# The last block of a graph and feed-forward kernel: gate products first, up products in two column groups, down products in three groups

## The chip, the cores and the metric

The kernel runs on one core of one Trainium2 chip. The metric is device microseconds (us) of one execution, as the median of several runs. A profile of one execution shows where the time lies on the engines: TensorE (PE, with its weight loads as PEld), VectorE (DVE), ScalarE (ACT), GpSimd (POOL) and SyncE (SP, which issues the loads and stores here).

## The reference, cut to what matters

```python
# 1250 nodes, 1024 features, float32
x = x + gnn(layernorm(x), edges, ...)          # graph attention over 20000 edges
xn = layernorm(x)
gate = fp4_linear(xn, w_gate)                  # 1024 -> 352
y    = fp4_linear(xn, w_up)                    # 1024 -> 352
h    = silu(gate) * y
x = x + fp4_linear(h, w_down)                  # 352 -> 1024
# fp4_linear(a, w): a and w are each rounded to a 4-bit grid with one scale per
# 16 elements of a row (scale = max|a| / 6), then multiplied
```

The change touches only the second half, from `gate` on. There the activations are rounded in the kernel: `h` (352 values per node, 22 groups of 16) must be complete within a group of 16 before that group is rounded.

## The kernel before

Nodes are worked in NB = 10 blocks of BN = 125 rows. After the graph part, the feed-forward part goes block by block, and each engine has its own program, written out by hand; semaphores order the engines among each other. One block b takes these steps:

- TensorE `gate_up(b)`: 8 row chunks of the turned input `xqT` times the weights `gu_sb`, alternating between gate (PSUM bank 5) and up (bank 6), 352 columns each. A float32 matmul stands as two passes in the profile, each with its own weight load, so these 16 matmuls are 32 rows of TensorE (line 1623). One semaphore, `gu_ready`, is raised behind the last of them.
- ScalarE `gate_silu(b)` reads the gate from bank 5 (line 733).
- VectorE `hidden(b)` multiplies it with the up product (line 1265) and calls `quantise`, ten more instructions on 352 columns (lines 873 to 886). In the middle of it ScalarE's `below_h(b)` (line 737) scales the same data, and VectorE waits for it.
- TensorE `turn_hq(b)` transposes the rounded `h_q` in three pieces of 128, 128 and 96 columns (line 1632) into bank 7, ScalarE `hqT_out(b)` copies them to `hqT` in two instructions (lines 741 and 743), and TensorE `down(b)` multiplies: two halves of 512 output columns, in banks 0 and 3, 3 matmuls (6 passes) each (line 1643).
- VectorE `second_residual(b)` adds each half to `x1` (line 1275), and SyncE stores the block in two DMAs, 112 rows and 13 rows (lines 483 and 484).

The blocks are interleaved on TensorE: `gate_up(b)` is issued first, then `turn_hq(b - 1)`, the transposes of the next block's input, and `down(b - 1)`. Behind the loop come `turn_hq(9)` and `down(9)` with nothing to interleave. TensorE, VectorE and ScalarE each take their own instructions in order.

Of the kernel before, what the change touches and what calls it, by code (L numbers as in the profile page):

```python
# [13 lines left out]
N, IN, HID, H, D = 1250, 1024, 256, 4, 64  # L14
E, INTER, FP4 = 20000, 352, 16
P = 128
NB = 10
BN = N // NB
# [26 lines left out]
XR_BANKS = (4, 2, 3)  # L45
UP_BANKS = ((5, 0), (6, 1), (5, 0), (3, 0)) + ((4, 4),) * (NB - 4)
DOWN_BANKS = (0, 3)
SPLIT = 112
QCOLS = (P, P, INTER - 2 * P)
MAGIC = 1.5 * 2.0 ** 22  # L50
# [31 lines left out]
def gnn_ffn(nc, x, xT, src, dst, rms, w_down, w_lr, att, w_up, f_gu, f_down, out, xl_table, gu_table, dn_table):  # L82
# [4 lines left out]
    with ctx:  # L87
# [78 lines left out]
        h_m = c1.take(INTER, parts=BN)  # L166
        h_q = c1.take(INTER, parts=BN)
        hqT = c1.take(3, BN)

# [229 lines left out]
        def _(sp):  # L401
# [75 lines left out]
            sp.dma_start(dn_sb[:, 0:2, :], dn_table[0:2 * P].rearrange("(c p) n -> p c n", p=P)).then_inc(weights_back, 16)  # L477
            sp.dma_start(dn_sb[0:QCOLS[2], 2, :], dn_table[2 * P:INTER]).then_inc(weights_back, 16)

            with sp.Fori(0, NB) as b:  # L480
                sp.wait_ge(out_ready, b + 1)
                one = x1[:, bass.ds(b, 1), :].rearrange("p a f -> p (a f)")
                sp.dma_start(out[bass.ds(b * BN, SPLIT), :], one[0:SPLIT]).then_inc(out_stored, 16)
                sp.dma_start(out[bass.ds(b * BN + SPLIT, BN - SPLIT), :], one[SPLIT:BN]).then_inc(out_stored, 16)
            sp.wait_ge(out_stored, 32 * NB)


        @block.gpsimd
# [39 lines left out]
        def _(act):  # L528
# [206 lines left out]
            def below_h(b):  # L735
                act.wait_ge(h_rounding_in, b + 1)
                nc.scalar.activation(h_w, h_v, ACT.Copy, scale=1.0 - 2.0 ** -24).then_inc(h_exact, 1)

            def hqT_out(b):
                act.wait_ge(hq_turned, b + 1)  # L740
                nc.scalar.activation(hqT[:, 0:2, :], bank[7][:, 0:2 * BN].rearrange("p (c n) -> p c n", c=2),
                                     ACT.Copy).then_inc(hq_copied, 1)
                nc.scalar.activation(hqT[0:QCOLS[2], 2, :], bank[7][0:QCOLS[2], 2 * BN:3 * BN],  # L743
                                     ACT.Copy).then_inc(hq_copied, 1)
# [11 lines left out]
            for b in range(NB):  # L756
                if b + 1 < NB:
                    below_x(b + 1)
                gate_silu(b)
                if b:  # L760
                    hqT_out(b - 1)
                below_h(b)
                if b + 1 < NB:
                    xqT_out(b + 1)
                if b + 2 < NB:
                    normalise(b + 2)
                if b + 5 < NB:
                    attended_out(b + 5)
            hqT_out(NB - 1)


        @block.vector
        def _(dve):
# [488 lines left out]
            def hidden(b):  # L1262
# [5 lines left out]
                    dve.wait_ge(hq_turned, b)  # L1268
                quantise(h_y, h_v, h_w, h_m, h_q, BN, INTER, h_rounding_in, h_exact, b + 1).then_inc(hq_ready, 1)

            def second_residual(b):
                for half in range(2):
                    dve.wait_ge(down_ready, 2 * b + half + 1)
                    row = x1[:, bass.ds(b, 1), half * 512:half * 512 + 512].rearrange("p a f -> p (a f)")
                    done = nc.vector.tensor_tensor(row, row, bank[DOWN_BANKS[half]][0:BN, :], ALU.add)
                done.then_inc(out_ready, 1)
# [29 lines left out]
            for b in range(NB):  # L1306
                if b and b + 1 < NB:
                    quantise_x(b + 1)
                if b + 3 < NB:
                    first_residual(b + 3, 0)  # L1310
                    half_statistics(b + 3, 0)
                hidden(b)
                if b + 3 < NB:
                    first_residual(b + 3, 1)
                    half_statistics(b + 3, 1)
                    variance(b + 3)
                if b:
                    second_residual(b - 1)
                if b + 3 < NB:
                    normaliser(b + 3)  # L1320
            second_residual(NB - 1)


        @block.tensor
        def _(pe):
# [290 lines left out]
            def gate_up(b):  # L1616
# [7 lines left out]
                                  start=(k == 0), stop=(k == KC - 1))  # L1624
                last.then_inc(gu_ready, 1)

            def turn_hq(b):
                pe.wait_ge(hq_ready, b + 1)

                pe.wait_ge(attended_copied, min(b + 6, NB))  # L1630
                for k in range(3):
                    last = nc.tensor.transpose(bank[7][0:QCOLS[k], k * BN:(k + 1) * BN], h_q[:, k * P:k * P + QCOLS[k]],
                                               ident[0:BN, 0:BN])
                last.then_inc(hq_turned, 1)

            def down(b):
                pe.wait_ge(hq_copied, 2 * b + 2)
                if not isinstance(b, int) or b:

                    pe.wait_ge(out_ready, b)  # L1640
                for half in range(2):
                    for k in range(3):
                        last = mm(bank[DOWN_BANKS[half]][0:BN, :], hqT[0:QCOLS[k], k, :],  # L1643
                                  dn_sb[0:QCOLS[k], k, half * 512:half * 512 + 512], start=(k == 0), stop=(k == 2))
                    last.then_inc(down_ready, 1)

            pe.wait_ge(wu_in, 16)
            turn_attended(0)
# [16 lines left out]
            turn_xq(0)  # L1665
            pe.wait_ge(x1_ready, 5)
            pe.wait_ge(weights_back, 48)
            for b in range(NB):
                gate_up(b)
                if b == 0:  # L1670
                    pe.wait_ge(attended_ready, 4)
# [18 lines left out]
                if b + 4 < NB:  # L1690
# [2 lines left out]
                    else:  # L1693
                        pe.wait_ge(x1_ready, 2 * (b + 3) + 2)
                    project_up(b + 4, 0)
            turn_hq(NB - 1)
            down(NB - 1)


# [33 lines left out]
```

## Time and profile before

| | us |
|---|---|
| median of 3 runs (lowest, highest) | 619.09 (618.34, 620.46) |
| the profiled execution's own time | 620.31 |
| span of its profile | 618.5 |
| TensorE busy in the span | 547.8 (89%) |
| VectorE busy in the span | 490.8 (79%) |
| ScalarE busy in the span | 216.3 (35%) |

The span runs from the first to the last instruction on the core; the execution's own time is 1.81 us longer. Busy shares are averages over stages with different limits, so what counts for a change is read from the stage in which it lies: here the last 27 us, from the start of the last block's `gate_up` at 591.56 us.

### The profile page before, as it was taken

The page shows a single profiled execution, that of the slowest core. Times are in us where ns is not written, and L with a number is a line of the kernel's source. Part 1 is how long each engine was busy: PE and PEld are TensorE (multiplying, and loading weights), DVE is VectorE, ACT ScalarE, POOL GpSimd, SP SyncE. Part 2 cuts the span into 40 slices and gives each one's busy share as a digit, 9 for nine tenths or more (in the row PEclk, how much of TensorE's full clock was granted, in tenths as well). Part 3 has the DMA queues.
Part 4 walks back from the last instruction along what each step waited for, and adds up shares of the span by engine and source line. Part 5 has one row for each costly group of instructions (what it writes and reads, how often), then busy time and mean ns, then how long its engine had stood idle before and what let it go on. Part 6 is the DMA issues. An engine that isn't in the chain of part 4 may idle for free.

```text
span 618.5 us, 8430 instructions
## 1 busy us (share of the span) xinstructions
PE 547.8 (89%) x2295; PEld 385.7 (62%) x2296; DVE 490.8 (79%) x929; ACT 216.3 (35%) x468; POOL 170.3 (28%) x188
## 2 busy tenths in 40 slices
PE   7999987889898888872999999669889999999996
PEld 6888856667666565651788888235546555555552
DVE  4875789798988985458898786799979999999833
ACT  0114544555454533323655543022313122221210
POOL 0000777777777777760000000000000000000000
PEclk9999999898999999996799999788979999999999
DMA  8972455555555443430000499500001111011112
GB/s 283 346 212 55 124 162 165 171 171 161 160 151 144 130 119 105 109 97 0 2 0 0 97 255 211 201 0 2 0 1 33 33 35 33 1 33 34 34 33 66
DMA packets 37479, 61.39 MB, mean 99 GB/s; under 512 B 5176, under 2 KB 27305, under 8 KB 37453
## 3 DMA queue, kind: packets, MB, share of 16 engines
q1 hardware_dynamic: 29485, 38.96, 22.0%
q0 software_dynamic: 7968, 22.11, 13.3%
q8 instruction: 13, 0.21, 0.2%
q14 instruction: 13, 0.11, 0.1%
HBM read 50.31 MB, written 10.75 MB: 99 GB/s over the span
## 4 chain that ended last, share of the span: by engine, by line
PE 50%; POOL 22%; DVE 12%; issue 8%; DMA 5%; ACT 1%; SPq 0%; ACTq 0%; DVEq 0%
POOL arena L516 22%; PE psum L1556 13%; PE psum L1623 11%; PE psum L1643 8%; PE psum L1347 6%; PE psum L1603 5%; DMA arena<-xl_table,idx 5%; PE psum L1363 1%; PE psum L1612 1%; PE psum L1565 1%; DVE arena L884 1%; DVE arena L876 1%; DVE arena L885 1%; DVE arena L886 1%; DVE q_max L873 1%
## 5 line engine op out<-in xcount | busy, mean ns | idle before, releaser
L516 POOL DMA_INDIRECT arena<-xl_table,idx x166 | 160.3, 966 | 62.8 <-issue 48.1
L1453 PE MATMUL psum<-arena,slide 128*128 (+1 forms) x332 | 103.4, 393 | 13.7 <-DMA arena<-xl_table,idx 12.9
L1448 PE MATMUL psum<-xr_all,onehotT 125*128 x332 | 102.4, 390 | 0.1
L1623 PE MATMUL psum<-arena 128*125 128x352 f32 x320 | 99.5, 470 | 1.8 <-ACT arena L727 1.8
L1001 DVE SCALAR_TENSOR_TENSOR msg<-psum,att_row 128x512 f32<-128x512 f32 x83 | 57.0, 687 | 42.4 <-PE psum L1453 41.4
L1556 PE MATMUL psum<-arena,scratch 128*125 (+1 forms) x332 | 88.6, 406 | 1.1 <-DVE arena L1130 0.9
L1623 PEld LDWEIGHTS psum<-arena 128*125 128x125 f32 x320 | 61.4, 192 | 40.8 <-issue 7.6
L524 POOL TENSOR_TENSOR r_y<-r_a,r_half 125x1 f32<-125x1 f32 x10 | 5.8, 583 | 277.4 <-DVE r_a L1244 277.4
L1453 PEld LDWEIGHTS psum<-arena,slide 128*128 128x128 f32 x332 | 60.4, 191 | 34.4 <-issue 17.1
L594 ACT ACTIVATE scratch<-psum,part_no 125x256 f32<-125x256 f32 x83 | 39.0, 470 | 95.6 <-PE psum L1438 93.3
L1448 PEld LDWEIGHTS psum<-xr_all,onehotT 125*128 125x128 f32 x332 | 57.6, 192 | 10.5 <-issue 0.4
L1556 PEld LDWEIGHTS psum<-arena,scratch 128*125 128x125 f32 x332 | 57.2, 191 | 8.1 <-issue 2.1
L1130 DVE TENSOR_TENSOR arena<-arena,xr_all (+1 forms) x83 | 56.3, 686 | 0.5
L1009 DVE TENSOR_REDUCE score<-msg 128x512 f32 (+1 forms) x83 | 55.9, 674 | 0.0
L1643 PE MATMUL psum<-arena 128*125 128x512 f32 (+1 forms) x120 | 53.7, 596 | 1.3 <-ACT arena L743 1.3
L1603 PE MATMUL psum<-arena 128*125 128x512 f32 x80 | 41.9, 659 | 5.6 <-DVE arena L1235 4.6
L1438 PE MATMUL psum<-scratch,slide 83*125 83x256 bf16 x83 | 23.6, 287 | 17.2 <-issue 15.8
L1643 PEld LDWEIGHTS psum<-arena 128*125 128x125 f32 (+1 forms) x120 | 21.9, 190 | 26.2 <-issue 24.4
L1347 PE MATMUL psum<-arena 128*128 128x250 f32 x160 | 35.1, 375 | 0.7 <-DVE arena L799 0.7
L597 ACT ACTIVATE onehotT<-scratch 125x256 f32<-125x256 f32 x83 | 34.6, 417 | 2.6
L1347 PEld LDWEIGHTS psum<-arena 128*128 128x128 f32 x160 | 29.9, 189 | 5.0 <-issue 1.6
L722 ACT ACTIVATE arena<-arena 125x1024 f32<-125x1024 f32 x10 | 10.6, 1058 | 63.9 <-DVE arena L876 63.9
(224 smaller groups left out, 691.7 us busy)
## 6 DMA issues: line engine op xcount, KB each, us to landing
arena<-xT SPq DMA_DIRECT2D x5, 1000.0 KB, 9.9
arena<-x SPq DMA_DIRECT2D x9, 512.0 KB, 9.5
arena<-x SPq DMA_DIRECT2D x1, 4480.0 KB
out<-arena SPq DMA_DIRECT2D x10, 448.0 KB
arena<-gu_table SPq DMA_DIRECT2D x1, 2816.0 KB, 37.6
arena<-xl_table,idx POOLq DMA_INDIRECT x166, 2.8
arena<-f_gu SPq DMA_DIRECT2D x5, 512.0 KB, 5.1
gu_table<-arena SPq DMA_DIRECT2D x5, 512.0 KB, 4.0
```

Source lines behind the costliest of these rows:

```text
L516: nc.gpsimd.indirect_dma_start(out=gathered[:, s, :], out_offset=None, in_=xl_table[:, :], in_offset=bass.IndirectOffsetOnAxis(ap=idx[:, s ...
L594: nc.scalar.activation(apart[:, g % 2, :], bank[g % 2][0:BN, 0:2 * P], ACT.Abs, bias=part_no[0:BN, 0:1], scale=-1.0).then_inc(apart_ready, 1)
L1001: nc.vector.scalar_tensor_tensor(weighted[:, g % 2, :].rearrange("p (u h d) -> p u h d", u=2, h=H), messages_at(g).rearrange("p (u h d) -> ...
L1009: nc.vector.tensor_reduce(group_at(score_all, i, g, 2 * H, SPAN), weighted[:, g % 2, :].rearrange("p (a d) -> p a d", d=D), AX.X, ALU.add) ...
L1130: nc.vector.tensor_tensor(rows, rows, part(ext_all, EXT).rearrange("p (u e) -> p u e", u=2)[:, :, 0:H].unsqueeze(3).broadcast_to([P, 2, H, ...
L1347: last = mm(bank[c % 2][:, half * CH:(half + 1) * CH], wd_sb[:, k, half * P:half * P + P], xT_sb[:, k, c * CH:(c + 1) * CH], start=(k == 0 ...
L1448: mm(messages_at(g)[:, u * HID:(u + 1) * HID], onehotT[:, g % SLOTS, u, :], xr_all[0:BN, bass.ds(columns[u], HID)], start=True, stop=False)
L1453: last = mm(messages_at(g)[:, u * HID:(u + 1) * HID], ident, row_at(arena[:, :], at if i is None else i * (2 * SPAN * ROW * WORD) + at, HI ...
L1556: mm(sums_all[:, bass.ds(columns[u], HID)], wide_onehot[:, slot, u, :], step_part(i, g, u, arena[:, :], ROW)[:, 0:HID], start=False, stop= ...
L1603: last = mm(bank[UP_BANKS[b][half]][0:BN, :], attendedT[:, b, c, :], wu_sb[:, c, half * 512:half * 512 + 512], start=(c == 0), stop=(c == 1))
L1623: last = mm(bank[5 + half][0:BN, 0:INTER], xqT[:, k, :], gu_sb[:, k, half * INTER:(half + 1) * INTER], start=(k == 0), stop=(k == KC - 1))
L1643: last = mm(bank[DOWN_BANKS[half]][0:BN, :], hqT[0:QCOLS[k], k, :], dn_sb[0:QCOLS[k], k, half * 512:half * 512 + 512], start=(k == 0), sto ...
```

## The change

All blocks but the last (`LAST` = 9) keep their steps. For the last block:

- TensorE computes the 8 gate matmuls first (`last_gate`), then `turn_hq(8)`, then the up product in two column groups, columns 0 to 255 into bank 6 and 256 to 351 into bank 4 (`last_up`), each behind its own raise of `gu_ready`. The two halves of `down(8)` follow, with the transposes of the last block's first column group between them and those of its second behind them (`turn_last`).
- VectorE and ScalarE work on the two column groups one after the other (`hidden_last`, `below_last`): the eleven instructions of VectorE and the one of ScalarE stand twice, on 256 and on 96 columns.
- The last block's turned `h` goes to a room of its own (`last_hqT`, where `attendedT` lay), and `down_last` computes output columns 0 to 511, 512 to 767 and 768 to 1023 in banks 1, 2 and 4, each with a residual of its own (`last_residual`) and a store of its own, now 13 rows first and 112 rows second.

```diff
 DOWN_BANKS = (0, 3)
+LAST = NB - 1
+LAST_DOWN = ((1, 0, 512), (2, 512, 256), (4, 768, 256))
+LAST_UP_BANKS = (6, 4)
+LAST_COLUMNS = ((0, 256), (256, INTER))
 SPLIT = 112
...
         hqT = c1.take(3, BN)
+        last_hqT = attendedT[:, 0:2, :, :].rearrange("p b c n -> p (b c) n")[:, 0:3, :]
...
-            with sp.Fori(0, NB) as b:
+            with sp.Fori(0, NB - 1) as b:
                 sp.wait_ge(out_ready, b + 1)
...
                 sp.dma_start(out[bass.ds(b * BN + SPLIT, BN - SPLIT), :], one[SPLIT:BN]).then_inc(out_stored, 16)
-            sp.wait_ge(out_stored, 32 * NB)
+            for n, (_, first, width) in enumerate(LAST_DOWN):
+                sp.wait_ge(out_ready, NB + n)
+                columns = slice(first, first + width)
+                sp.dma_start(out[LAST * BN + SPLIT:N, columns], x1[SPLIT:BN, LAST, columns]).then_inc(out_stored, 16)
+                sp.dma_start(out[LAST * BN:LAST * BN + SPLIT, columns], x1[0:SPLIT, LAST, columns]).then_inc(out_stored, 16)
+            sp.wait_ge(out_stored, 32 * (NB - 1 + len(LAST_DOWN)))
...
+            def below_last(part):
+                first, end = LAST_COLUMNS[part]
+                act.wait_ge(h_rounding_in, NB + part)
+                nc.scalar.activation(h_w[:, first:end], h_v[:, first:end], ACT.Copy, scale=1.0 - 2.0 ** -24).then_inc(h_exact, 1)
+            def last_hqT_out(part):
+                act.wait_ge(hq_turned, NB + part)
+                if part == 0:
+                    nc.scalar.activation(last_hqT[:, 0:2, :], bank[7][:, 0:2 * BN].rearrange("p (c n) -> p c n", c=2),
+                                         ACT.Copy).then_inc(hq_copied, 1)
+                else:
+                    nc.scalar.activation(last_hqT[0:QCOLS[2], 2, :], bank[5][0:QCOLS[2], 0:BN], ACT.Copy).then_inc(hq_copied, 1)
             def hqT_out(b):
...
                     hqT_out(b - 1)
+                if b == LAST:
+                    below_last(0)
+                    below_last(1)
+                    last_hqT_out(0)
+                    last_hqT_out(1)
+                    continue
                 below_h(b)
...
                     attended_out(b + 5)
-            hqT_out(NB - 1)
...
                 quantise(h_y, h_v, h_w, h_m, h_q, BN, INTER, h_rounding_in, h_exact, b + 1).then_inc(hq_ready, 1)
+            def hidden_last(part):
+                first, end = LAST_COLUMNS[part]
+                dve.wait_ge(gate_read, NB)
+                dve.wait_ge(gu_ready, NB + 1 + part)
+                y, v, w, m, q = (a[:, first:end] for a in (h_y, h_v, h_w, h_m, h_q))
+                nc.vector.tensor_tensor(y, h_s[:, first:end], bank[LAST_UP_BANKS[part]][0:BN, 0:end - first],
+                                        ALU.mult).then_inc(gu_used, 1)
+                dve.wait_ge(gu_used, NB + part)
+                dve.wait_ge(hq_turned, LAST)
+                quantise(y, v, w, m, q, BN, end - first, h_rounding_in, h_exact, NB + part).then_inc(hq_ready, 1)
+            def last_residual():
+                for n, (room, first, width) in enumerate(LAST_DOWN):
+                    dve.wait_ge(down_ready, 2 * LAST + n + 1)
+                    row = x1[:, LAST, first:first + width]
+                    nc.vector.tensor_tensor(row, row, bank[room][0:BN, 0:width], ALU.add).then_inc(out_ready, 1)
...
                     half_statistics(b + 3, 0)
-                hidden(b)
+                if b < LAST:
+                    hidden(b)
+                else:
+                    hidden_last(0)
+                    hidden_last(1)
                 if b + 3 < NB:
...
                     normaliser(b + 3)
-            second_residual(NB - 1)
+            last_residual()
...
+            def last_gate():
+                pe.wait_ge(xq_copied, 2 * NB)
+                pe.wait_ge(gu_used, LAST)
+                for k in range(KC):
+                    last = mm(bank[5][0:BN, 0:INTER], xqT[:, k, :], gu_sb[:, k, 0:INTER], start=(k == 0), stop=(k == KC - 1))
+                last.then_inc(gu_ready, 1)
+            def last_up(part):
+                first, end = LAST_COLUMNS[part]
+                for k in range(KC):
+                    last = mm(bank[LAST_UP_BANKS[part]][0:BN, 0:end - first], xqT[:, k, :],
+                              gu_sb[:, k, INTER + first:INTER + end], start=(k == 0), stop=(k == KC - 1))
+                last.then_inc(gu_ready, 1)
+            def turn_last(part):
+                pe.wait_ge(hq_ready, NB + part)
+                if part == 0:
+                    for k in range(2):
+                        last = nc.tensor.transpose(bank[7][:, k * BN:(k + 1) * BN], h_q[:, k * P:(k + 1) * P], ident[0:BN, 0:BN])
+                else:
+                    last = nc.tensor.transpose(bank[5][0:QCOLS[2], 0:BN], h_q[:, 2 * P:INTER], ident[0:BN, 0:BN])
+                last.then_inc(hq_turned, 1)
+            def down_half(half):
+                for k in range(3):
+                    last = mm(bank[DOWN_BANKS[half]][0:BN, :], hqT[0:QCOLS[k], k, :],
+                              dn_sb[0:QCOLS[k], k, half * 512:half * 512 + 512], start=(k == 0), stop=(k == 2))
+                last.then_inc(down_ready, 1)
+            def down_last(room, first, width):
+                for k in range(3):
+                    if k != 1:
+                        pe.wait_ge(hq_copied, 2 * LAST + 1 + k // 2)
+                    last = mm(bank[room][0:BN, 0:width], last_hqT[0:QCOLS[k], k, :], dn_sb[0:QCOLS[k], k, first:first + width],
+                              start=(k == 0), stop=(k == 2))
+                last.then_inc(down_ready, 1)
             def turn_hq(b):
...
                 for half in range(2):
-                    for k in range(3):
-                        last = mm(bank[DOWN_BANKS[half]][0:BN, :], hqT[0:QCOLS[k], k, :],
-                                  dn_sb[0:QCOLS[k], k, half * 512:half * 512 + 512], start=(k == 0), stop=(k == 2))
-                    last.then_inc(down_ready, 1)
+                    down_half(half)
...
             pe.wait_ge(weights_back, 48)
-            for b in range(NB):
+            for b in range(LAST):
                 gate_up(b)
...
                     project_up(b + 4, 0)
-            turn_hq(NB - 1)
-            down(NB - 1)
+            last_gate()
+            turn_hq(LAST - 1)
+            last_up(0)
+            last_up(1)
+            pe.wait_ge(hq_copied, 2 * LAST)
+            pe.wait_ge(out_ready, LAST - 1)
+            down_half(0)
+            turn_last(0)
+            down_half(1)
+            turn_last(1)
+            for room, first, width in LAST_DOWN:
+                down_last(room, first, width)
...
```

TensorE's program at the last block before: the `gate_up(9)` matmuls, `turn_hq(8)`, then `down(8)` (behind these rows the same two kinds of row stand once more for block 9). The names in brackets are the semaphores that the row waits for.

```order
L1623 MATMUL psum<-arena 125x352 [waits gu_used,xq_copied]
L1623 MATMUL psum<-arena 125x352 x15
L1632 MATMUL psum<-slide,arena 128x125 [waits attended_copied,hq_ready]
L1632 MATMUL psum<-slide,arena 128x125
L1632 MATMUL psum<-slide,arena 96x125
L1643 MATMUL psum<-arena 125x512 [waits out_ready,hq_copied]
L1643 MATMUL psum<-arena 125x512 x5
```

TensorE's program there now, from the last of the transposes of `turn_hq(8)` on: L1686 is `last_up`, L1701 `down_half`, L1694 and L1696 `turn_last`, L1709 the first group of `down_last` (512 columns; the two groups of 256 columns stand behind it in the same way).

```order
L1718 MATMUL psum<-slide,arena 96x125
L1686 MATMUL psum<-arena 125x256 x8
L1686 MATMUL psum<-arena 125x96 x8
L1701 MATMUL psum<-arena 125x512 [waits out_ready,hq_copied]
L1701 MATMUL psum<-arena 125x512 x2
L1694 MATMUL psum<-slide,arena 128x125 [waits hq_ready]
L1694 MATMUL psum<-slide,arena 128x125
L1701 MATMUL psum<-arena 125x512 x3
L1696 MATMUL psum<-slide,arena 96x125 [waits hq_ready]
L1709 MATMUL psum<-arena 125x512 [waits hq_copied]
L1709 MATMUL psum<-arena 125x512
L1709 MATMUL psum<-arena 125x512 [waits hq_copied]
```

The up product has moved behind `turn_hq(8)` and stands in two groups; the transposes of block 9 have moved from behind `down(8)` into it.

VectorE's program at its end before: the last steps of `quantise` in `hidden(9)` (the wait for `h_exact` is that for ScalarE), and the four residual additions of blocks 8 and 9.

```order
L880 TENSOR_SCALAR arena<-arena 125x352 [waits dve_own]
L883 TENSOR_SCALAR arena<-arena 125x352 [waits h_exact]
L884 TENSOR_TENSOR arena<-arena 125x352 [waits dve_own]
L885 TENSOR_TENSOR arena<-arena 125x352 [waits dve_own]
L886 TENSOR_TENSOR arena<-arena,q_scale 125x352 [waits dve_own]
L1275 TENSOR_TENSOR arena<-arena,psum 125x512 [waits down_ready] x4
```

VectorE's program at its end now: the second column group's `quantise`, then the residuals of block 8 and of block 9's three groups.

```order
L903 RECIPROCAL q_max<-q_scale 125x6 [waits dve_own]
L904 TENSOR_TENSOR arena<-arena,q_max 125x96 [waits dve_own]
L907 TENSOR_SCALAR arena<-arena 125x96 [waits h_rounding_in]
L908 TENSOR_SCALAR arena<-arena 125x96 [waits dve_own]
L911 TENSOR_SCALAR arena<-arena 125x96 [waits h_exact]
L912 TENSOR_TENSOR arena<-arena 125x96 [waits dve_own]
L913 TENSOR_TENSOR arena<-arena 125x96 [waits dve_own]
L914 TENSOR_TENSOR arena<-arena,q_scale 125x96 [waits dve_own]
L1320 TENSOR_TENSOR arena<-arena,psum 125x512 [waits down_ready] x2
L1314 TENSOR_TENSOR arena<-arena,psum 125x512 [waits down_ready]
L1314 TENSOR_TENSOR arena<-arena,psum 125x256 [waits down_ready] x2
```

The residuals of block 8 stand behind both column groups; the rounding of 96 columns stands behind that of 256, which has the same eleven rows.

## Rows read from the trace of the kernel before

**Rows 1.** The chain of waits: start, us and owner of two steps of steady blocks.
```profile
570.52 5.16 PE psum L1643 x12
...
591.72 9.48 PE psum L1623 x32
```

**Rows 2.** Timeline, TensorE and ScalarE in the last block: start us, us, engine line operation.
```profile
591.56 9.63 PE L1623 MATMUL psum<-arena 128*125 128x352 f32 x32
...
601.03 0.48 PE L1632 MATMUL psum<-slide,arena 125*128 125x125 f32 x3
...
601.23 0.46 ACT L733 ACTIVATE arena<-psum 125x352 f32<-125x352 f32 x1 [11.89 <-PE psum L1623]
...
602.17 5.42 PE L1643 MATMUL psum<-arena 128*125 128x512 f32 x12 [0.66 <-ACT arena L743]
...
608.54 5.42 PE L1643 MATMUL psum<-arena 128*125 128x512 f32 x12 [0.63 <-ACT arena L743]
```

**Rows 3.** Timeline, VectorE in the last block, same columns.
```profile
601.72 0.52 DVE L1265 TENSOR_TENSOR arena<-arena,psum 125x352 f32<-125x352 f32 x1 [9.28 <-ACT arena L733]
...
606.05 0.53 DVE L886 TENSOR_TENSOR arena<-arena,q_scale 125x352 f32<-125x352 f32 x1
...
614.00 0.69 DVE L1275 TENSOR_TENSOR arena<-arena,psum 125x512 f32<-125x512 f32 x1 [1.89 <-PE psum L1643]
```

**Rows 4.** Groups by shape, VectorE from 555 us: busy us, mean ns of one.
```profile
L884 DVE TENSOR_TENSOR arena<-arena 125x1024 f32<-125x1024 f32 x2 | 2.4, 1224 | 0.1
...
L884 DVE TENSOR_TENSOR arena<-arena 125x352 f32<-125x352 f32 x4 | 2.1, 526 | 0.1
...
L880 DVE TENSOR_SCALAR arena<-arena 125x1024 f32<-125x1024 f32 x2 | 1.4, 694 | 0.1
...
L880 DVE TENSOR_SCALAR arena<-arena 125x352 f32<-125x352 f32 x3 | 1.0, 344 | 0.1
...
L875 DVE RECIPROCAL q_max<-q_scale 125x22 f32<-125x22 f32 x3 | 0.9, 291 | 0.1
```

**Rows 5.** Timeline, two stretches of narrow matmuls on TensorE.
```profile
6.95 3.62 PE L1336 MATMUL psum<-arena 128*128 128x256 f32 x16
...
585.49 1.07 PE L1612 MATMUL psum<-slide,arena 125*128 125x125 f32 x8
```

**Rows 6.** Timeline, SyncE's store issues: an earlier pair and the last pair.
```profile
58.30 0.32 SPq L450 DMA_DIRECT2D xl_table<-arena  x1
58.66 0.36 SPq L451 DMA_DIRECT2D xl_table<-arena  x1
...
614.97 0.32 SPq L483 DMA_DIRECT2D out<-arena  x1
615.53 0.32 SPq L484 DMA_DIRECT2D out<-arena  x1
```

**Rows 7.** Windows over the last stores: busy of each engine, PEclk, DMA share, GB/s.
```profile
614.70:615.70 1.00, 0.00 (x0) 0.00 (x0) 0.00 (x0) 0.00 (x0) 0.00 (x0) 1.00 0.00 0
615.70:616.70 1.00, 0.00 (x0) 0.00 (x0) 0.00 (x0) 0.00 (x0) 0.00 (x0) 1.00 1.01 283
616.70:617.70 1.00, 0.00 (x0) 0.00 (x0) 0.00 (x0) 0.00 (x0) 0.00 (x0) 0.88 0.63 229
```

**Rows 8.** DMA issues: KB each, us from issue to landing.
```profile
gu_table<-arena SPq DMA_DIRECT2D x1, 256.0 KB, 2.6
...
rms_sb<-rms SPq DMA_DIRECT2D x1, 4.0 KB, 1.6
```

**Rows 9.** Windows: busy of each engine, granted clock as PEclk.
```profile
281.00:290.00 9.00, 2.64 (x17) 1.83 (x16) 7.33 (x14) 5.48 (x14) 0.00 (x0) 0.61 0.00 0
393.34:399.84 6.50, 6.50 (x10) 2.78 (x10) 4.52 (x7) 0.00 (x0) 0.00 (x0) 0.56 0.29 78
400.61:404.29 3.68, 3.68 (x10) 1.67 (x10) 2.92 (x9) 1.05 (x1) 0.57 (x1) 1.00 0.00 0
600.73:613.96 13.23, 11.94 (x32) 5.08 (x30) 6.52 (x14) 1.92 (x6) 0.00 (x0) 1.00 0.12 39
```

## The prediction

> **What bounds the kernel now.** I read the chain of waits first, then the timeline of the last 27 us, because the change touches nothing ahead of the last block. In the steady blocks the chain stays on TensorE without a gap: 12 down passes of 512 columns take 5.16 us, and the 32 passes of a gate and up product 9.48 us [rows 1], that is 0.43 and 0.296 us per pass. The reader should see in the timeline that this ends with the last block [rows 2]. From 591.56 to 601.03 TensorE does the last `gate_up`; only then does ScalarE start on the gate (601.23, after 11.89 us of waiting) and VectorE on the product (601.72, idle for 9.28 us [rows 3]). TensorE stalls twice: 0.66 us before the `down(8)` that starts at 602.17, and 0.63 us before the `down(9)` that starts at 608.54, each time for the copies of the transposed `h` [rows 2]. VectorE's chain for block 9 (601.72 to 606.05 + 0.53 = 606.58, so 4.86 us [rows 3]) lies wholly beside `down(8)` and is not on the path. What follows is: `down(9)`, the last residual (614.00 to 614.69 [rows 3]), the two stores (issued at 614.97 and 615.53 [rows 6]) and the end of the span at 618.5. So the path is TensorE's queue to 613.96, and then 4.5 us in which TensorE has nothing to do.
>
> **The change, step by step**, on the clock of that profile.
>
> *TensorE, new order.* The gate products: 16 passes x 0.296 = 4.74, to 596.30. The three transposes of `turn_hq(8)`: three took 0.48 us [rows 2] and eight 1.07 [rows 5], so five more cost 0.59, 0.12 each, and three end the slot at 596.66. First up group, 16 passes of 256 columns: 16 took 3.62 us [rows 5] with the tail of the last, some 0.15 (the 32 passes of a block show 9.63 in the timeline [rows 2] and 9.48 in the chain [rows 1]), so 0.216 each, 3.46, to 600.12; its results are there at about 600.3. Second up group, 16 passes of 96 columns: no row shows float32 passes this narrow. By columns alone a pass would be 96/352 of 0.296, 0.08 us; but each pass loads its own weights, and passes of 125 columns with a load each go at 0.12 [rows 5], while those of 256 go at 0.216. I take 0.12, the nearest in width: 1.92 us, to 602.04. The bounds are 1.3 and 3.5 us. In sum the products take 10.1 us in place of 9.48: the split costs 0.6.
>
> `down(8)` needs `hqT` of block 8, whose transposes are now followed by 5.4 us of up products; ScalarE's copies (0.65 us here, from the transposes' end at 601.51 to 602.17 [rows 2]) lie under these, so the stall of 0.66 is gone. First half: 6 x 0.43 = 2.58, to 604.62.
>
> *VectorE.* The chain on 352 columns took 4.86 us. Operations at full width cost about 0.16 us + 1.04 ns per column (526 ns at 352, 1224 at 1024), the cheaper kind 0.16 + 0.52 ns (344 and 694 [rows 4]). Of the eleven, six are of the dear kind and three of the cheap, one (291 ns for 22 groups) goes by groups, one hardly changes. On 256 columns: 4.86 - 6 x 0.10 - 3 x 0.05 = 4.1 us. On 96: 4.86 - 6 x 0.27 - 3 x 0.13 - 0.1 = 2.75. So two groups take 6.85 us in place of 4.86, but they start at 600.3 in place of 601.72: the first is ready at 604.4, the second at 607.15. TensorE reaches the first transposes at 604.62 and, after 0.24 us for two of them and 2.58 for the second half of `down(8)`, the last transpose at 607.44. Both are in time, by 0.2 and 0.3 us: no stall, and no slack to speak of. If that cover is gone, TensorE waits for just the difference.
>
> A rule of the Trainium skill speaks against this step. VectorE: DVE Perf Modes, "The TRN2 errata — SBUF-src ops pay a fixed extra latency per instruction", advises tiles of at least 512 elements, so that a fixed cost per instruction is spread. The rows here agree that there is one, 0.16 us, and 11 more instructions pay it, 1.8 us. By the rule alone the change would lose that; by the rows the 1.8 us stand under the products of block 8.
>
> *The last products.* One transpose, to 607.56. ScalarE's copy of that third piece has 4 passes of the first group (1.72 us) to hide under; it took about 0.3 us (0.65 with the first copy), so the stall of 0.63 is gone as well. 512 columns: 6 x 0.43, to 610.14. Two groups of 256: 12 x 0.216 = 2.59, to 612.73, results at 612.9. Before it was 613.96 [rows 2]: 1.06 less.
>
> *Residual.* VectorE adds 256 columns in place of 512. The row for 512 shows 0.69, that for 352 with one operand in PSUM 0.52 [rows 3], so 0.42 for 256: 612.95 to 613.37, against 614.69, another 0.27 less. The residuals of block 8 have slid behind both chains (to about 607.2 to 608.6); their stores are issued near 609 and have left the queue when the first group's store comes at about 611.
>
> *Store.* Before, the issues stand at 0.28 and 0.84 us behind the residual's end, with register arithmetic for the block number between them. Now there is none, and a pair without it stands 0.36 us apart [rows 6]: 613.65 and 614.01. Data then starts to move: before, 0.75 us after the first issue (none in the window up to 615.70), then at 283 and 229 GB/s [rows 7], 500 KB until about 617.7, and 0.8 us from there to the span's end. Now 125 KB remain in the last group, of which the 112 rows are 112 KB: 614.01 + 0.7 + 0.45 + 0.8 = 616.0. The landing times bound this: 1.6 us for 4 KB, 2.6 for 256 KB [rows 8]; with 0.4 us of program end behind them the end lies at 616.0 or 617.0.
>
> **The sum.** 1.06 + 0.27 + 0.19 (second issue 0.64 behind the residual's end, not 0.84) + 0.9 to 1.0 of transfer = about 2.5, and 618.5 - 2.5 = 616.0. I take 2.4 for the steps between semaphores that nobody counts. The profiled execution took 620.31 itself, 1.81 over its span, and lies 1.2 above the median of 619.09; I subtract from the median: **616.7 us**.
>
> **Rivals.** What a measurement of this kernel can tell from no change is about 0.3%, 1.86 us; the forecast is only 0.5 us beyond it, so the class hangs on small terms.
>
> 1. *The narrow up products run at the pace of the 256-column ones*, because weight loads set it: 16 x 0.1 = 1.5 us more on TensorE, all on the path: gain 0.9, 618.2. For it: TensorE's loads are one per pass. Against it: passes with a load each at 0.12 [rows 5]. Chance 0.12.
> 2. *VectorE's two groups become the path.* If each of the 22 instructions costs 0.04 us more than worked out, the second group is ready 0.9 us later, TensorE waits 0.6 before the last transpose: gain 1.8, 617.3. For it: margins of 0.2 and 0.3 us. Against: the costs come from the same instructions at two widths. Chance 0.12.
> 3. *The end of the store does not shrink with its size*, since the last pair waits for latency and not for bytes: landing stays 2.6 as for 256 KB: end at 617.0, gain 1.5, 617.6. For it: the row for 256 KB. Against: 4 KB landed in 1.6, and DMA was full in the window after 615.70. Chance 0.14. [...]
> 4. *Slower: TensorE's clock falls in the last block*, because the 96-column passes leave it less busy. The clock was granted at 0.61 and lower, in part at the 1.2 GHz level, where TensorE had been busy only 2.64 of 9 us; eight passes of 512 columns then took 6.50 us at 0.56, and 3.68 at 1.00 [rows 9], 0.35 us more each. Behind the narrow group come 18 passes of 512 and 12 of 256 columns, as many as 24 of 512: all at the low level cost 8.4 us, 625.1. It makes the kernel measurably slower from 12 of the 24 on (4.3 us). Against it: the last block before had 11.94 busy of 13.23 us at 1.00 [rows 9], with stalls that are now gone. Chance 0.04.
>
> **How the numbers follow.** Forecast 0.58 (gain 1.9 to 3.2), rivals 0.12, 0.12, 0.14, 0.04. The forecast gives nearly all of its chance to faster, and rivals 2 and 3, which lie just below the bound, about 0.1 together: faster 0.67. The rest of these and rival 1 are within 0.3%: 0.29. Slower 0.04. The range: the low end has the narrow passes at 0.08 (0.6 less) and a shorter landing, 615.5; the high end reaches rival 1 with a little more, 618.4.
>
> **What the profile after would show.** No wait for the copies of `hqT` before `down_half(0)` and in `down_last`; 96-column passes about 0.12 us apart; waits of TensorE for VectorE before the two `turn_last` under 0.2 us; the last residual of 0.42 us ending near 613.4, if the block starts at the same time; and the end 2.0 us behind the last issue in place of 3.0. The prediction is wrong if TensorE shows a gap of over half a us behind 602, if the narrow passes are over 0.15 us apart, or if the end keeps its 3.0 us.

## The result, and the profile after

The changed kernel takes 617.35 us (median of 22 runs, 614.12 to 619.5) against 619.65 us (22 runs, 618.04 to 622.95) for the kernel before on the same chips: a ratio of 0.9948, with a 95% interval of 0.9933 to 0.9962. By the ratio that is 3.2 us, by its interval 2.4 to 4.2; the medians lie 2.3 us apart. The profile's span went from 618.5 to 615.5 us.

A span alone says little at this size: the last gate product (the first pass of block 9's gate) started at 591.56 us before and at 591.23 after, and in the twelve profiles of the changed kernel and of the experiments it started anywhere from 589.00 to 592.98, though the instructions ahead of it are the same. So every length below is counted from the start of the last gate product. By that measure the last block took 26.95 us before (618.51 - 591.56) and 24.32 after (615.55 - 591.23): 2.63 less.

The timeline of the changed kernel from there on, answering to [rows 2, 3, 6] (columns: start us, us, engine, line, operation):

```profile
591.23 4.90 PE L1680 MATMUL psum<-arena 128*125 128x352 f32 x16
...
595.96 0.48 PE L1718 MATMUL psum<-slide,arena 125*128 125x125 f32 x3
...
596.28 5.34 PE L1686 MATMUL psum<-arena 128*125 128x256 f32 x32
...
600.01 0.42 DVE L1304 TENSOR_TENSOR arena<-arena,psum 125x256 f32<-125x256 f32 x1 [7.89 <-PE psum L1686]
...
601.46 2.77 PE L1701 MATMUL psum<-arena 128*125 128x512 f32 x6
...
603.65 0.42 DVE L914 TENSOR_TENSOR arena<-arena,q_scale 125x256 f32<-125x256 f32 x1
...
604.13 0.43 PE L1694 MATMUL psum<-slide,arena 125*128 125x125 f32 x2
...
604.40 2.74 PE L1701 MATMUL psum<-arena 128*125 128x512 f32 x6
...
606.48 0.26 DVE L914 TENSOR_TENSOR arena<-arena,q_scale 125x96 f32<-125x96 f32 x1
...
606.98 0.27 PE L1696 MATMUL psum<-slide,arena 125*96 125x125 f32 x1
...
607.09 5.34 PE L1709 MATMUL psum<-arena 128*125 128x512 f32 x18
...
612.47 0.42 DVE L1314 TENSOR_TENSOR arena<-arena,psum 125x256 f32<-125x256 f32 x1 [0.88 <-PE psum L1709]
...
612.92 0.32 SPq L493 DMA_DIRECT2D out<-arena  x1
613.28 0.35 SPq L494 DMA_DIRECT2D out<-arena  x1
```

No matmul row of TensorE carries a wait any more. Its last result stands at 612.43 (607.09 + 5.34), 21.20 us behind the start; before it was 22.40 (613.96 - 591.56): 1.20 less. The residual ends at 612.89 (612.47 + 0.42), 21.66 behind the start against 23.13: 1.47 less, so 0.27 more than TensorE's part. From there to the end of the span it is 2.66 us (615.55 - 612.89) in place of 3.82 (618.51 - 614.69): 1.16 less. The three make the 2.63. Each is read from one profile, but the stage repeats well: in the eight profiles that have this order on TensorE (the changed kernel, e2 and e5 to e10) its last result stands 21.18 to 21.22 us behind the start.

Windows over the same stretch (busy us of each engine, granted clock as PEclk, DMA share, GB/s) show TensorE busy throughout, at a granted clock of 1.00; the first is the gate and up products with block 8's transposes between them, the second all behind them:

```profile
591.23:601.46 10.23, 10.23 (x53) 8.00 (x51) 2.00 (x6) 0.89 (x3) 0.00 (x0) 1.00 0.16 50
601.46:612.43 10.97, 10.97 (x35) 5.60 (x33) 7.10 (x22) 1.24 (x4) 0.00 (x0) 1.00 0.22 66
```

The narrow passes, a merged row of TensorE's timeline (15 of the 16), and the group of their weight loads (busy us, mean ns of one). The row's 1.80 us hold 14 steps from one start to the next and the last pass, which lasts 0.27, so a step is 0.109 us.

```profile
599.82 1.80 PE L1686 MATMUL psum<-arena 128*125 128x96 f32 x15
...
L1686 PEld LDWEIGHTS psum<-arena 128*125 128x125 f32 x16 | 1.9, 189 | 0.1
```

### The profile page after: what moved, and what is told of

It is laid out like the page before. It is cut to its first block, busy times and chain, and to the rows that moved or that the text cites. A ratio compares the mean times of both kernels' runs of the same rounds, so it can differ in the third digit from the quotient of the medians.

```text
span 615.5 us, 8484 instructions
## 1 busy us (share of the span) xinstructions
PE 547.6 (89%) x2317; PEld 389.0 (63%) x2318; DVE 492.4 (80%) x941; ACT 216.1 (35%) x469; POOL 170.9 (28%) x188
## 4 chain that ended last, share of the span: by engine, by line
PE 50%; POOL 22%; DVE 12%; issue 8%; DMA 6%; ACT 1%; SPq 0%; DVEq 0%
POOL arena L526 22%; PE psum L1605 14%; PE psum L1672 9%; PE psum L1701 8%; DMA arena<-xl_table,idx 6%; PE psum L1396 6%; PE psum L1652 5%; PE psum L1412 1%; PE psum L1661 1%; PE psum L1614 1%; DVE arena L912 1%; DVE arena L904 1%; DVE arena L913 1%; DVE arena L914 1%; DVE q_max L901 1%
## 5 line engine op out<-in xcount | busy, mean ns | idle before, releaser
L1672 PE MATMUL psum<-arena 128*125 128x352 f32 x288 | 89.9, 472 | 1.7 <-ACT arena L737 1.7
L1672 PEld LDWEIGHTS psum<-arena 128*125 128x125 f32 x288 | 55.4, 193 | 37.0 <-issue 7.1
L1701 PE MATMUL psum<-arena 128*125 128x512 f32 (+1 forms) x108 | 48.1, 592 | 0.0
L1701 PEld LDWEIGHTS psum<-arena 128*125 128x125 f32 (+1 forms) x108 | 19.4, 187 | 21.4 <-issue 21.4
```

What stands on the lines that cost most here:

```text
L1672: last = mm(bank[5 + half][0:BN, 0:INTER], xqT[:, k, :], gu_sb[:, k, half * INTER:(half + 1) * INTER], start=(k == 0), stop=(k == KC - 1))
```

## The experiments

"End" is the span's end, counted from the start of the last gate product: 26.95 us before, 24.32 after. The timed ratio is to the kernel before, run beside each.

| run | what it is | end | ratio (95% interval) |
|---|---|---|---|
| changed kernel | | 24.32 | 0.9948 (0.9933 to 0.9962) |
| e1 | down groups, residuals, stores alone | 25.55 | 0.9989 (0.9971 to 1.0007) |
| e2 | gate first and up groups alone | 25.75 | 0.9999 (0.9981 to 1.0016) |
| e3 | one up group | 24.56 | 0.9969 (0.9946 to 0.9992) |
| e4 | nothing beside the rounding | 32.20 | 1.0071 (1.0046 to 1.0095) |
| e5 | one store of the last block | 25.63 | 0.9984 (0.9964 to 1.0004) |
| e6 | stores from two engines | 24.03 | 0.996 (0.9936 to 0.9984) |
| e7 | groups of 512, 384, 128 | 24.41 | 0.9941 (0.992 to 0.9961) |
| e8 | e6 and e7 together | 24.03 | 0.9951 (0.9933 to 0.997) |
| e9 | 112 rows stored first | 24.03 | 0.9937 (0.9916 to 0.9958) |
| e10 | 512, 256, 128, 128, two engines | 23.72 | 0.993 (0.9906 to 0.9955) |
| e11 | block 9's transposes behind block 8 | 24.83 | 0.9954 (0.9932 to 0.9975) |

The timed intervals are some 0.2% wide to either side, 1.2 us, so they don't separate the changed kernel from most of its variants; for that I read the last block in the profiles, of which there is one for each run. What the block is shorter or longer by in them lies within the timed interval for the changed kernel and every variant, e2's at its very edge.

**e1 and e2: the two halves of the change.** e1 takes the kernel before and gives block 9's `down` the three groups, without the products' new order (the residuals and the stores of the three groups, as in the change, are cut here):

```diff
...
-            down(NB - 1)
+            pe.wait_ge(hq_copied, 2 * NB)
+            for room, first, width in LAST_DOWN:
+                for k in range(3):
+                    last = mm(bank[room][0:BN, 0:width], hqT[0:QCOLS[k], k, :], ...)
+                last.then_inc(down_ready, 1)
```

> Only the second half of the change: the last block's down product in three groups with banks, residuals and stores of their own; its gate and up products, the rounding and the order of the products of block 8 are those of before. Theory (three terms add up: TensorE 1.2 us, last residual 0.27, end of the store 1.2): both stalls of TensorE of about 0.65 us stay, the residual and the store give 0.3 + 1.2, so 1.5 us faster than before (ratio near 0.9976), and the end lies 2.2 us behind the last issue. Rival (the end of a store is latency that does not shrink with the bytes): 0.3 to 0.5 us faster, ratio 0.9993, and 3.0 us from the last issue to the end.

e2 takes the changed kernel and goes back to two halves, and to the one store of the loop:

```diff
-LAST_DOWN = ((1, 0, 512), (2, 512, 256), (4, 768, 256))
+LAST_DOWN = ((1, 0, 512), (2, 512, 512))
...
```

> Only the first half of the change: gate first, up product and rounding in two column groups, transposes of block 9 between and behind the halves of block 8's down product; block 9's down product in two halves of 512 columns in banks 1 and 2, with one store of the whole block in the end as before. Theory: TensorE's last result comes 1.2 us earlier than before, counted from the start of the last gate product, and nothing else changes: 1.2 us faster than before, ratio near 0.998. Rival (the two chains of VectorE or the narrow passes give the saved stalls back): within 0.3 us of before.

e1's timeline keeps both stalls of TensorE to the hundredth, 0.66 and 0.63 [rows 2], and its last store is as short as in the changed kernel:

```profile
core 0 of [0], span 616.6 us
...
601.66 5.42 PE L1656 MATMUL psum<-arena 128*125 128x512 f32 x12 [0.66 <-ACT arena L750]
...
608.03 5.44 PE L1713 MATMUL psum<-arena 128*125 128x512 f32 x18 [0.63 <-ACT arena L750]
...
614.32 0.35 SPq L491 DMA_DIRECT2D out<-arena  x1
```

Its end is 25.55, 1.40 less than before, and it lies 2.28 us behind the last issue (616.60 - 614.32), as the theory had it. e2's TensorE ends 21.18 us behind the start, as in the changed kernel, and the old store follows; end 25.75, 1.20 less. Together 2.60, where the whole change has 2.63: in the profiles the halves add up and don't touch each other. The timed runs bear this out less well. e1's expected 0.9976 lies within its interval, but e2's expected 0.998 lies at the very edge of its own, and e2's ratio of 0.9999 is what the rival said; the two gains by time (0.1% and none) reach the 0.5% of the whole only towards the far ends of the intervals. A small part of that can be found on record: an execution of e2 took 2.03 us longer than its span on average (1.80 to 2.60), one of the kernel before, run beside it, 1.81 (1.76 to 1.87), so some 0.2 us of e2's gain is lost outside the span. For the rest no row of either profile shows a cause.

**e3: one group in place of two.**

```diff
-LAST_COLUMNS = ((0, 256), (256, INTER))
+LAST_COLUMNS = ((0, INTER),)
...
             down_half(0)
-            turn_last(0)
             down_half(1)
-            turn_last(1)
+            turn_last(0)
```

> The whole change, but the up product and the rounding in one group of 352 columns (gate still first, block 9's three transposes behind both halves of block 8's down product). TensorE saves the 0.5 us that the narrow passes cost; VectorE starts at about 10.0 us behind the gate's start in place of 8.8 and takes 4.9 us, so its result comes at 14.9, where TensorE is done with block 8 at 15.0. Theory (what matters is that the rounding lies beside 5.2 us of down products, and one group of 4.9 us fits just as two do): then only the copy of the transposed pieces is exposed, about 0.4 us, against 0.75 us saved: within 0.4 us of the changed kernel on either side. Rival (the two column groups are what brings the gain): 1 us or more slower than the changed kernel, near 0.998 of before or above.

The theory held: 24.56, 0.24 slower. TensorE's timeline has the whole up product in 4.90 us (the two groups took 5.34), and then a wait for the copy:

```profile
598.03 4.90 PE L1684 MATMUL psum<-arena 128*125 128x352 f32 x16
602.77 5.32 PE L1696 MATMUL psum<-arena 128*125 128x512 f32 x12
607.95 0.54 PE L1691 MATMUL psum<-slide,arena 125*128 125x125 f32 x3
608.96 3.28 PE L1704 MATMUL psum<-arena 128*125 128x512 f32 x8 [0.47 <-ACT arena L757]
```

TensorE's last result stands 21.42 us behind the start (608.96 + 5.44 - 592.98), so the gate's early start and the products of block 8 behind it bring nearly 1.0 of the 1.20 us; the two column groups bring the remaining 0.22 (0.24 at the end of the span).

**e4: the cover taken away.** Block 8's products, with the two waits ahead of them, stand in front of the up product.

```diff
             turn_hq(LAST - 1)
-            last_up(0)
-            last_up(1)
             pe.wait_ge(hq_copied, 2 * LAST)
             pe.wait_ge(out_ready, LAST - 1)
             down_half(0)
+            down_half(1)
+            last_up(0)
+            last_up(1)
             turn_last(0)
-            down_half(1)
             turn_last(1)
```

> The whole change, but block 8's down product stands ahead of the up product, so that nothing lies beside the rounding of the two groups. Theory (the 6.8 us of VectorE cost nothing only because of that cover): TensorE waits some 0.8 us for block 8's copies, then 2.7 us ahead of the first transposes and 2.5 us ahead of the last: 5.5 to 6 us slower than the changed kernel, 2.5 to 3 us slower than before (ratio 1.004 to 1.005), more if the clock falls in the two gaps. Rival (the gain comes from the gate's early start and the groups alone, wherever block 8's products stand): within 1 us of the changed kernel.

7.88 us slower than the changed kernel. TensorE waits 0.66 us for the copies of block 8, as before the change, then 2.51 and 1.99 us for VectorE, and from about 609.8 on, within the first of these gaps, the clock is granted at 0.50, which is the 1.2 GHz level (TensorE's timeline, then windows):

```profile
596.93 5.42 PE L1701 MATMUL psum<-arena 128*125 128x512 f32 x12 [0.66 <-ACT arena L766]
...
610.03 0.68 PE L1694 MATMUL psum<-slide,arena 125*128 125x125 f32 x2 [2.51 <-DVE arena L914]
612.69 0.44 PE L1696 MATMUL psum<-slide,arena 125*96 125x125 f32 x1 [1.99 <-DVE arena L914]
612.93 7.20 PE L1709 MATMUL psum<-arena 128*125 128x512 f32 x18
```

```profile
600.00:609.80 9.80, 7.52 (x38) 5.64 (x36) 3.58 (x11) 0.42 (x1) 0.00 (x0) 1.00 0.00 0
609.80:616.60 6.80, 4.59 (x8) 2.11 (x9) 3.72 (x14) 0.82 (x3) 0.00 (x0) 0.50 0.24 75
```

The 18 passes of `down(9)` took 7.20 us in place of 5.34, so 1.86 of the 7.88 came through the clock. The three waits make 5.16 of the rest. The remaining 0.86 no row gives alone: a row's wait is counted from the modelled end of the last pass and not from its slot, and the transposes too were slower at that clock (0.68 us against 0.43).

**e11: the transposes behind block 8.** One line moved, `turn_last(0)` behind `down_half(1)`.

> The whole change, but the transposes of block 9's first column group stand behind both halves of block 8's down product with those of the second, not between the halves. Theory (between the halves the copy of the first two pieces, 0.36 us plus the way to it and back, is hidden; behind them it is not): TensorE waits 0.4 to 0.6 us ahead of the last block's first group, end at 24.6 to 24.9 in place of 24.3. Rival (TensorE pays as much for the transposes in between, which waited for VectorE): 24.3.

End 24.83, 0.51 slower, with the copy of the first two pieces (0.38 us on ScalarE from 605.05) now in front of TensorE:

```profile
604.64 0.38 PE L1694 MATMUL psum<-slide,arena 125*128 125x125 f32 x2
604.86 0.27 PE L1696 MATMUL psum<-slide,arena 125*96 125x125 f32 x1
605.49 4.79 PE L1709 MATMUL psum<-arena 128*125 128x512 f32 x15 [0.36 <-ACT arena L757]
```

**e5 to e10: what the end of the store hangs on.** e5 stores the last block as a whole behind its last residual:

```diff
-            for n, (_, first, width) in enumerate(LAST_DOWN):
-                sp.wait_ge(out_ready, NB + n)
...
+            sp.wait_ge(out_ready, NB - 1 + len(LAST_DOWN))
...
```

> The whole change, but the last block is stored as a whole behind its third residual (13 rows of 4 KB, then 112 rows), so that 500 KB in place of 125 KB are under way at the end. All numbers from the start of the last gate product. Theory (the end of the store shrinks with its bytes, at some 280 GB/s): last residual at 21.7 us as in the changed kernel, end at 25.3 in place of 24.3. Rival (latency): end at 24.3 to 24.5.

25.63, 1.31 slower: it is the bytes. The 0.3 us over the expectation is about the 0.39 us by which the 13 rows, issued first, delay the large store; that this is the reason was not tested with this store.

e6 lets ScalarE issue the 13 rows:

```diff
-                sp.dma_start(out[LAST * BN + SPLIT:N, columns], ...).then_inc(out_stored, 16)
...
+            for n, (_, first, width) in enumerate(LAST_DOWN):
+                act.wait_ge(out_ready, NB + n)
+                columns = slice(first, first + width)
+                act.dma_start(out[LAST * BN + SPLIT:N, columns], ...).then_inc(out_stored, 16)
```

> The whole change, with the 13 rows of each of the three stores issued by ScalarE, which has nothing left to do there, and the 112 rows by SyncE. Theory (the two issues of SyncE stand one behind the other on the path, 0.36 us): end at 23.9 to 24.0 us behind the start of the last gate product in place of 24.3. Rival (the end hangs on when the transfer engines are done, not on the issue): 24.2 to 24.3.

24.03, as expected. e7 changes the widths, `LAST_DOWN = ((1, 0, 512), (2, 512, 384), (4, 896, 128))`, and e8 takes both edits:

> The whole change, with down groups of 512, 384 and 128 columns in place of 512, 256 and 256. Theory: the last residual ends 0.15 us earlier (21.5), but SyncE still issues the second group's stores (two issues of 0.36 us from 21.2 on), so the last issue comes 0.2 us later and gives back what the smaller store saves: end at 24.2 to 24.4. Rival (the smaller last group counts in full): 23.9 to 24.0.

> Both: down groups of 512, 384 and 128 columns, and the 13 rows of each store issued by ScalarE. Theory: the last issue comes right behind the last residual, at 21.55 in place of 22.05, and 62 KB are left: end at 23.5 to 23.7, so 0.6 to 0.8 us faster than the changed kernel, ratio to before 0.994. Rival (what is left at the end is latency): 23.9 to 24.0.

e7 ended at 24.41, at the far edge of what was expected: its last residual was done at 612.00, but SyncE was still issuing the second group and came to the third only at 612.39. e8 missed: the last issue came at 21.55, as reckoned, but the end at 24.03, where the rival had it. The issues of e7, then e8's last residual, its last issue of SyncE and the windows from there on:

```profile
611.71 0.29 DVE L1314 TENSOR_TENSOR arena<-arena,psum 125x128 f32<-125x128 f32 x1
611.99 0.35 SPq L494 DMA_DIRECT2D out<-arena  x1
612.39 0.39 SPq L493 DMA_DIRECT2D out<-arena  x1
```

```profile
610.24 0.29 DVE L1317 TENSOR_TENSOR arena<-arena,psum 125x128 f32<-125x128 f32 x1
610.55 0.41 SPq L493 DMA_DIRECT2D out<-arena  x1
...
610.55:611.30 0.75, 0.00 (x0) 0.00 (x0) 0.00 (x0) 0.00 (x0) 0.00 (x0) 1.00 0.34 90
611.30:611.90 0.60, 0.00 (x0) 0.00 (x0) 0.00 (x0) 0.00 (x0) 0.00 (x0) 1.00 0.84 266
611.90:612.20 0.30, 0.00 (x0) 0.00 (x0) 0.00 (x0) 0.00 (x0) 0.00 (x0) 1.00 0.36 97
```

Behind the last issue the windows still move some 256,000 bytes (rates times lengths), which is all of the last two groups (384 and 128 columns of 125 rows, 4 bytes each); the larger of the two, issued 0.39 us ahead, had yet to move, so the small last store had nothing to gain. That left two readings, the bytes on the way or a floor behind the last issue, which e9 (the two `dma_start` lines exchanged) and e10 (`LAST_DOWN` with a fourth group, `(6, 896, 128)`) were to tell apart:

> The whole change, but each of the three stores issues its 112 rows first and its 13 rows second, as before the change. In all runs so far the last packet of a store ended 0.75 to 0.85 us ahead of the span's end, so what counts is when the larger store is issued. Theory (the 112 rows decide, and they are issued 0.36 us earlier): end at 23.9 to 24.1 us behind the start of the last gate product in place of 24.3. Rival (whichever store is issued last decides, at 1.5 us from its issue to its last packet): 24.3.

> Down groups of 512, 256, 128 and 128 columns (the fourth in bank 6), 13 rows issued by ScalarE and 112 by SyncE. With 512, 384 and 128 the small last group came 0.4 us behind a group of 192 KB and gained nothing over three groups of 512, 256, 256 with two queues (both ended at 24.03). Theory (what is left to move at the end decides): the last residual ends at 21.5, only 62 KB behind it and 62 KB 0.65 us ahead of it: end at 23.4 to 23.7, and a ratio to before of 0.993 to 0.995. Rival (a floor of latency behind the last issue of some 2.4 us): 23.9 to 24.0.

e9 ended at 24.03: SyncE issued the large store 0.36 us earlier and the end came 0.29 earlier, with two issues at the same times as in the changed kernel (21.69 and 22.06 behind the start; there 21.69 and 22.05); the last issue does not decide. Its issues:

```profile
612.49 0.32 SPq L493 DMA_DIRECT2D out<-arena  x1
612.86 0.40 SPq L494 DMA_DIRECT2D out<-arena  x1
```

e10 ended at 23.72, at the far edge of what I expected, and 0.31 below e8 with the same time of the last issue. Its rows, and the windows over the end:

```profile
611.20 0.29 DVE L1317 TENSOR_TENSOR arena<-arena,psum 125x128 f32<-125x128 f32 x1 [0.37 <-PE psum L1712]
611.51 0.32 SPq L493 DMA_DIRECT2D out<-arena  x1
611.52 0.37 ACTq L800 DMA_DIRECT2D out<-arena  x1
```

```profile
611.50:612.10 0.60, 0.00 (x0) 0.00 (x0) 0.00 (x0) 0.00 (x0) 0.00 (x0) 1.00 0.76 210
612.10:612.80 0.70, 0.00 (x0) 0.00 (x0) 0.00 (x0) 0.00 (x0) 0.00 (x0) 1.00 0.38 97
612.80:613.60 0.80, 0.00 (x0) 0.00 (x0) 0.00 (x0) 0.00 (x0) 0.00 (x0) 1.00 0.00 0
```

Data moves until 612.8; the last 0.86 us to the span's end at 613.66 are empty. Before, there is an empty stretch as well, some 0.7 us long:

```profile
617.20:617.80 0.60, 0.00 (x0) 0.00 (x0) 0.00 (x0) 0.00 (x0) 0.00 (x0) 0.71 0.42 157
617.80:618.50 0.70, 0.00 (x0) 0.00 (x0) 0.00 (x0) 0.00 (x0) 0.00 (x0) 0.50 0.00 0
```

From the issue of the large store to the end it took 3.54 us with 448 KB (before, 618.51 - 614.97; e5, issued at 611.66, has 3.56), 2.34 in e9 and in e6 (issued at 611.92) with 112 KB, and 2.15 in e10 with 56 KB. So there is a part that goes by the bytes and a part that no variant moved: from 448 to 112 KB and from 112 to 56 KB the time fell by much the same, 0.34 to 0.36 us for each 100 KB, which leaves by estimate some 1.95 us for a store of no size.

```profile
611.66 0.35 SPq L492 DMA_DIRECT2D out<-arena  x1
...
611.92 0.33 SPq L493 DMA_DIRECT2D out<-arena  x1
```

e10 is the fastest version by the profile (23.72) and has the lowest timed ratio, 0.993 (0.9906 to 0.9955); its interval overlaps that of the changed kernel.

## Why the prediction held, step by step

The forecast was 2.4 us on the median, and 616.7 us in a range of 615.5 to 618.4. The ratio gives 3.2 us with 2.4 at the near end of its interval, the medians 2.3, and the last block in the profiles 2.63. The 617.35 lies 0.65 above the 616.7, of which 0.56 is the starting point: the 619.09 was the median of 3 runs, and over 22 it is 619.65.

- *TensorE's order.* Forecast 1.06 less, measured 1.20. Gate and first up group came at the paces read from the rows of before (4.73 and 3.46 us); the three transposes between them took 0.32 us and not 0.36. The narrow passes cost 0.109 us each, not 0.12, nor the 0.08 of their columns nor the 0.216 of the wider ones: rival 1 is out.
- *VectorE's two groups.* The first was forecast ready 12.84 us behind the start, and stands at 12.84 (603.65 + 0.42 - 591.23); the second 15.59, measured 15.51 (606.48 + 0.26 - 591.23). The first transposes began 0.06 us behind their slot, since TensorE arrived 0.2 us earlier than reckoned; the second did not wait. Rival 2 is out, but its point was right: e4 shows the price once the products of block 8 are not beside this work.
- *The fixed cost per instruction.* VectorE paid it on eleven more instructions, and the 96-column ones show it: 0.26 us where columns alone would be 0.10. The rule of the Trainium skill that was weighed there (VectorE: DVE Perf Modes, the section on the TRN2 errata) describes the rows rightly, and the time did not follow it, because the instructions were off the path.
- *Residual.* 0.42, as worked out.
- *The store.* Two errors that cancelled. The issue came 0.03 us behind the residual (612.92 against 612.89), not 0.28, the delay of the loop's store, which the forecast had kept although it had said that the block number need not be worked out any more; e2, which goes back to the loop, has 0.27 again. And the end came 2.27 us behind the last issue (615.55 - 613.28), not 2.0. Most of that is the transfer: it was put at 0.45 us, at the rates of the 448 KB store, and took 0.70 at 164 GB/s, with 0.82 ahead of it (forecast 0.7) and 0.75 behind (0.8):

```profile
613.28:614.10 0.82, 0.00 (x0) 0.00 (x0) 0.00 (x0) 0.00 (x0) 0.00 (x0) 1.00 0.12 34
614.10:614.80 0.70, 0.00 (x0) 0.00 (x0) 0.00 (x0) 0.00 (x0) 0.00 (x0) 1.00 0.55 164
614.80:615.50 0.70, 0.00 (x0) 0.00 (x0) 0.00 (x0) 0.00 (x0) 0.00 (x0) 0.93 0.00 0
```

  The sum of both, 2.66 from the residual to the end, was forecast as 2.6 (616.0 - 613.37); that this term came out so close is luck. Rival 3, an end that does not shrink, is out by e5 and e10.
- *The clock.* Granted at 1.00 throughout the block. 16 narrow passes did not take it down; in e4 a gap of 2.51 us stands around its fall.

What is not settled: why the timed ratio of the whole change (3.2 us) exceeds the 2.63 of the profiles, and the parts timed alone give less. Each difference lies within its interval, e2's at the edge, and what lies ahead of the last block scatters by up to 4 us between profiles; that this scatter is the reason was not tested.

## What to carry to other kernels

At the end of a pipelined kernel, look for work of the block before that can stand beside the last block's serial chain: putting 5.2 us of products beside the last rounding was worth nearly 1 us, and splitting the rounding only 0.24 more. Cut the last result into groups so that the final addition and store are small, and ask what is still on its way when the last store is issued: a small store behind a large one gained nothing (e8), an even taper with a second issuing engine did (e10, 0.31 us). And measure such a gain inside the stage that was changed, since a span of 618 us hides 2 us of it in the scatter of the rest.

## What the runs showed of the hardware that was not expected

- Float32 passes of 96 columns, each with a weight load of 125 columns of its own, follow at 0.109 us, though a single load row lasts 0.19 us in the profile (the mean of 16): the load rows overlap, and their mean length is no pace.
- Of two stores issued 0.36 us apart by SyncE, putting the large one first ended 0.29 us earlier (e9, 24.03 against 24.32).
- In e4 the granted clock fell to 0.50 within a single gap of TensorE of 2.51 us, and the kernel paid 1.86 us for it in the 18 passes of block 9 (7.20 against 5.34).
